# A transformer decoder layer on one core: a new order of all steps, staircase masks, denominators before values, one residual addition on another engine

## The chip, the cores and the metric

The kernel runs on one core of one Trainium2 chip. The metric is the device time of one execution in microseconds (us). The time before is 895.25 us, the median of three runs (895.17 to 895.61). One more execution was profiled; all views shown are of that one.

## The reference, cut to what matters

```python
# x: (16, 256, 256), ctx: (16, 120, 192), float32
x = layernorm(x + attn(x))             # 16 heads of 16, causal, ALiBi slopes
x = layernorm(x + cross(x, ctx))       # 16 heads of 64, 120 keys
x = layernorm(x + tanh(x @ W @ A1 @ A2 + bias))
...
scores = einsum('bhqd,bhkd->bhqk', q, k) * scale + alibi
scores = where(causal, scores, -inf)
out = einsum('bhqk,bhkd->bhqd', softmax(scores), v) @ Wo.T
```

All inputs are float32. The sixteen batch elements are independent of each other.

## The kernel before, in words

One batch element b passes six stages: X (split x into a coarse part "hi" and a rest "lo", project to q and k), A (causal self attention), R (its output projection, residual and layer norm), B (cross attention), S (its output projection, residual and layer norm) and C (feed forward with tanh, residual and layer norm). A product of hi and lo parts is three matmuls. Stages of four batch elements run interleaved: iteration i does X of i+2, A of i+1, R and B of i, S and C of i-1 (`OFFSET`). Iterations go from -2 to 16; 2 to 13 are a loop on the chip, the others are written out. Iteration 14 has no X left, 15 neither X nor A, 16 only S and C.

Within an iteration the order of the steps is written by hand, one list for each engine (lines 50 to 57): `PE_ORDER` for TensorE, `ACT_ORDER` for ScalarE, `DVE_ORDER` for VectorE, `POOL_ORDER` for GpSimd. Each engine goes through its list in order and waits on semaphores, so a step that waits holds up all behind it on that engine. SyncE issues the DMAs in an order of its own, which the change leaves as it is: in an iteration it stores the output of C, moves A's shift row into the stacks, loads the next context and x, writes q and k to memory and reads them back as stacks.

The steps: A.n0 to A.n5 are scores from which VectorE takes each row's maximum (line 930); A.mt transposes the maxima, ScalarE copies them out and a DMA puts them into the stack as the shift row; A.s0 to A.s5 are the scores again, transposed and shifted, that ScalarE exponentiates (line 798); A.o0 and A.o1 are the values (lines 545, 549). R.wo is the projection (line 452). B.x1t transposes the normalised x1 (line 599), B.ck and B.cv project the context's keys and values (452, 594), B.cq0 and B.cq1 the queries (425), B.n0 to B.n3 and B.mt give the maxima (624, 1003, 629), B.s0 to B.s3 the scores (639, 644), exponentiated at line 854, B.o0 to B.o3 the values and, with a column of ones, the denominators (659). For each B.o VectorE transposes the denominators (1009), takes the reciprocal (1011), transposes back (1014) and multiplies (1022); ScalarE and GpSimd split the result (B.h0 to B.h3, lines 843 and 1149, the steps "o_hi" and "o_lo"). S.wo projects it (425). C.x2t transposes the normalised x2 (688), C.ff is the feed forward (425), then come bias (1049), tanh (865), residual and statistics (C.res, lines 892 to 898), normalisation (902). The power for a layer norm's scale is GpSimd's (1117, 1119).

PSUM has two slots for the fills of A, X and R and two for those of B, S and C; a fill takes the slot of the fill before the last of its group and waits for that one's last reader (`slot_free`, `LAST_READER`). After the score matmuls of an A.n or A.s fill, four mask matmuls (line 488) add -1e30 to what is above the diagonal of the diagonal blocks; each contracts over 64 rows, and those of the two row halves j run side by side. `KEEP_BUSY` puts filler matmuls (line 460) ahead of some steps of the first and the last iterations.

Of the kernel before, what the change touches and what calls it, by code (L numbers as in the profile page):

```python
# [90 lines left out]
STEPS = {
    **{f"pe_{stage.lower()}": steps_of(PE_ORDER, stage, PE_PARTS) for stage in OFFSET},
# [8 lines left out]
    "act_b": steps_of(ACT_ORDER, "B", {"cs": "c_hi", "ck": "k_hi0 k_hi1", "x1t": "x_hi", "cq0": "q0_bank0 q0", "cq1": "q1_bank0 q1",  # L101
                            "cv0": "v0", "cv1": "v1", "mt": "mt",
                            "s0": "e0", "s1": "e1", "s2": "e2", "s3": "e3",
                            **{f"h{n}": f"o_hi{n}" for n in range(4)}}),
    "dve_b": steps_of(DVE_ORDER, "B", {"ck": "k_lo0 k_lo1", "x1t": "x_lo", "cq0": "q_lo0_bank0 q_lo0", "cq1": "q_lo1_bank0 q_lo1",
                            **{f"n{n}": f"m{n}" for n in range(4)},
                            **{f"o{n}": f"turn{n} rec{n} den{n} out{n}" for n in range(4)}}),
    "pool_b": steps_of(POOL_ORDER, "B", {"cs": "c_lo", **{f"h{n}": f"o_lo{n}" for n in range(4)}}),
# [7 lines left out]

def build_layer(nc, xT, x, cT, cF, wqT, wkT, wvT, woS, xwq, xwk, xwv, xwo, bo, fwT, fa1, fa2, fb,
# [3 lines left out]
    with ExitStack() as ctx:  # L121
# [297 lines left out]
        def _(pe):  # L419
# [36 lines left out]
            def keep_busy(step, b):  # L456

                spare = ps["B"][1] if b == 0 else ps["A"][1 - FILLS["A"].index("R.wo") % 2]
# [783 lines left out]
```

## Time and profile before

| | us |
|---|---|
| median of 3 runs | 895.25 |
| the profiled execution | 895.92 |
| its span, first to last instruction | 894.1 |
| TensorE busy in the span | 839.3 |
| VectorE busy | 626.6 |
| ScalarE busy | 362.9 |
| GpSimd busy | 196.1 |

In the profile PE is TensorE, PEld its weight loads, DVE VectorE, ACT ScalarE, POOL GpSimd, SP SyncE; L488 is line 488 of the kernel before. Busy time of PE is modelled from the matmuls' starts and lengths and overlaps; the distance from one start to the next tells what a group of matmuls costs. An arrow in brackets after an idle time names what ended it.

### The profile page before, as it was taken

To read this page: it belongs to the slowest core of one execution; us is meant where nothing else is said; L and a number is where in the kernel's file an instruction comes from. 1 tells how busy PE (TensorE), PEld (TensorE's weight loads), DVE (VectorE), ACT (ScalarE), POOL (GpSimd) and SP (SyncE) were. 2 spreads that over 40 slices of the span, in tenths; PEclk is the share of its full clock that TensorE was granted. 3 is DMA by queue.
4 is the path that set the end of the run, shared out by engine and by line. 5 is a ranking of instruction groups with operands and counts; after the bars stand their busy time and mean duration, and the time that the engine had idled before them with its cause. 6 is when DMAs were issued, how large, how long until landed. Compare 5 with 4: busy or idle time off the path is not lost.

```text
span 894.1 us, 24271 instructions
## 1 busy us (share of the span) xinstructions
PE 839.3 (94%) x9297; PEld 696.3 (78%) x9297; DVE 626.6 (70%) x1170; ACT 362.9 (41%) x588; POOL 196.1 (22%) x220
## 2 busy tenths in 40 slices
PE   6779999999999999999999999999999999999996
PEld 5548787877878788787878788797878878786865
DVE  3356686877768687777868687786868777686553
ACT  3324436243443525343452624344352434435230
POOL 2421221303122130303222130312213031212211
PEclk9779999999999999999999999999999999999998
DMA  5660404022040403114040412304040220400000
GB/s 175 229 186 11 141 25 131 23 85 80 12 139 24 139 12 107 56 24 127 24 139 12 126 36 61 102 12 139 24 138 13 87 76 15 126 26 11 13 1 12
DMA packets 64365, 65.28 MB, mean 73 GB/s; under 512 B 6982, under 2 KB 60390, under 8 KB 63974
## 3 DMA queue, kind: packets, MB, share of 16 engines
q1 hardware_dynamic: 64332, 64.81, 24.0%
q8 instruction: 24, 0.39, 0.2%
q14 instruction: 9, 0.07, 0.0%
HBM read 43.53 MB, written 20.97 MB: 72 GB/s over the span
## 4 chain that ended last, share of the span: by engine, by line
PE 57%; DVE 19%; issue 9%; ACT 8%; DMA 3%; SPq 3%; DVEq 1%; POOL 0%; ACTq 0%; POOLq 0%
PE ps_B L425 17%; PE ps_A L425 8%; PE ps_B L659 6%; DVE nmax L930 5%; DVE r L892 3%; PE ps_A L545 3%; PE ps_B L639 3%; ACT p_old L798 3%; PE ps_A L536 3%; PE ps_A L488 2%; PE ps_B L594 2%; DMA q_st<-shift 2%; ACT p_x L854 2%; PE ps_B L452 2%; PE ps_A L516 2%
## 5 line engine op out<-in xcount | busy, mean ns | idle before, releaser
L1149 POOL TENSOR_TENSOR cq_lo<-x,cq_hi 128x512 fp32r<-128x512 f32 x32 | 41.1, 1285 | 417.5 <-ACT cq_hi L843 417.5
L930 DVE TENSOR_REDUCE nmax<-ps_A 128x4 f32<-128x1024 f32 (+1 forms) x96 | 114.1, 1217 | 15.1 <-PE ps_A L488 12.8
L824 ACT COPY cv<-ps_B 120x512 f32<-120x512 f32 x32 | 18.7, 586 | 165.8 <-PE ps_B L594 165.8
L488 PE MATMUL ps_A<-mask_b,ident_b 64*128 64x256 bf16 (+2 forms) x768 | 77.8, 281 | 0.0
L1003 DVE TENSOR_REDUCE nmax_x<-ps_B 128x8 f32<-128x960 f32 x64 | 71.2, 1152 | 8.8 <-PE ps_B L624 8.8
L854 ACT ACTIVATE p_x<-ps_B 120x1024 f32<-120x1024 f32 x64 | 64.5, 1026 | 27.5 <-PE ps_B L644 27.5
L659 PE MATMUL ps_B<-p_x,cv 120*32 120x256 f32 x1024 | 68.1, 383 | 7.7 <-ACT p_x L854 7.7
L425 PE MATMUL ps_B<-x_hi,w_xq_hi 128*128 128x256 f32 x256 | 74.4, 291 | 0.0
L425 PE MATMUL ps_B<-w_xo_hi,cq_hi 128*128 128x256 f32 x256 | 73.5, 287 | 0.9 <-POOL cq_lo L1149 0.8
L1009 DVE STREAM_TRANSPOSE turned<-ps_B 128x256 f32<-128x256 f32 x64 | 28.6, 447 | 62.5 <-PE ps_B L659 62.2
L798 ACT ACTIVATE p_old<-ps_A 128x1024 f32<-128x1024 f32 x64 | 63.7, 1021 | 20.8 <-PE ps_A L488 20.8
L425 PE MATMUL ps_B<-w_xo_hi,cq_lo 128*128 128x256 f32 x256 | 71.9, 281 | 0.0
L425 PE MATMUL ps_B<-w_xo_lo,cq_hi 128*128 128x256 f32 x256 | 71.9, 281 | 0.0
L425 PE MATMUL ps_B<-x_hi,w_xq_lo 128*128 128x256 f32 x256 | 71.5, 279 | 0.0
L425 PE MATMUL ps_B<-x_lo,w_xq_hi 128*128 128x256 f32 x256 | 71.4, 279 | 0.0
L839 ACT CAST cq_hi<-ps_B 128x512 fp32r<-128x512 f32 x64 | 37.5, 586 | 71.5 <-PE ps_B L425 71.5
L536 PE MATMUL ps_A<-q_st,k_st 51*128 51x128 f32 (+1 forms) x512 | 50.5, 300 | 11.6 <-ACT p_old L798 5.0
L452 PE MATMUL ps_B<-c_T,w_xk 96*128 96x120 f32 x512 | 59.8, 275 | 0.3 <-DVE h_f L1049 0.3
L991 DVE TENSOR_TENSOR cq_lo<-ps_B,cq_hi 128x512 fp32r<-128x512 f32 x64 | 42.9, 688 | 24.5 <-ACT cq_hi L839 24.4
L452 PEld LDWEIGHTS ps_B<-c_T,w_xk 96*128 96x128 f32 x512 | 58.4, 192 | 0.6 <-DVE h_f L1049 0.6
L516 PE MATMUL ps_A<-k_st,q_st 50*128 50x256 f32 (+1 forms) x512 | 53.6, 310 | 5.4 <-DMA k_st<-scr_k 3.9
L536 PEld LDWEIGHTS ps_A<-q_st,k_st 51*128 51x128 f32 x512 | 37.4, 191 | 23.2 <-ACT p_old L798 7.4
(151 smaller groups left out, 2229.9 us busy)
## 6 DMA issues: line engine op xcount, KB each, us to landing
q_st<-scr_q SPq DMA_DIRECT2D x64, 128.0 KB, 2.5
k_st<-scr_k SPq DMA_DIRECT2D x64, 128.0 KB, 2.5
x_T<-in_xT SPq DMA_DIRECT2D x16, 256.0 KB, 3.2
scr_q<-q_hi SPq DMA_DIRECT2D x16, 256.0 KB, 3.3
scr_q<-q_lo SPq DMA_DIRECT2D x16, 256.0 KB, 3.5
scr_k<-k_hi SPq DMA_DIRECT2D x16, 256.0 KB, 3.6
scr_k<-k_lo SPq DMA_DIRECT2D x16, 256.0 KB, 3.8
q_st<-scr_q SPq DMA_DIRECT2D x64, 64.0 KB, 2.5
```

What stands on the lines that cost most here:

```text
L425: mm = nc.tensor.matmul(dst, lhs(a, k), rhs(c, k), start=(first and n == 0), stop=(last and n == 3 * len(ks) - 1))
L452: mm = nc.tensor.matmul(dst, lhs(k), rhs(k), start=(first and k == ks[0]), stop=(last and k == ks[-1]))
L488: mm = nc.tensor.matmul(diag, ident_b[rows, part, :], mask_b[rows, which, part, 0:per, sub], start=False, stop=True, skip_group_check=True)
L516: nc.tensor.matmul(S[:, j, i * keys:(i + 1) * keys], q_st[rows, m, qt], k_st[rows, m, 0:keys], start=(i == 0), stop=True, skip_group_check ...
L536: nc.tensor.matmul(S[:, j, i * nq:(i + 1) * nq], k_st[rows, m, keys], q_st[rows, m, qs], start=(i == 0), stop=True, skip_group_check=True)
L659: mm = nc.tensor.matmul(dst, wt, p_x[0:NK, n % 2, 2 * (j % 2) + j // 2, :], start=True, stop=True, tile_position=(0, SLOT * j))
L798: nc.scalar.activation(dst, S[:].rearrange("p k c -> p (k c)"), ACT.Exp, scale=HD ** -0.5).then_inc(s, 1)
L854: nc.scalar.activation(p_x[0:NK, n % 2].rearrange("p j c -> p (j c)"), S[0:NK].rearrange("p k c -> p (k c)"), ACT.Exp, scale=DX ** -0.5).t ...
L930: nc.vector.tensor_reduce(dst, src, AX.X, ALU.max, negate=True).then_inc(s, 1)
L991: nc.vector.tensor_tensor(lo, S[:, bank, :], hi.bitcast(F32), ALU.subtract).then_inc(s, 1)
L1003: nc.vector.tensor_reduce(nmax_x[:, t, 8 * half_:8 * half_ + 8].rearrange("p (i j) -> p j i", j=2), S[:, :, 0:4 * NK].rearrange("p j (i c) ...
L1149: nc.gpsimd.tensor_tensor(lo, o_raw[n % 2][:], hi.bitcast(F32), ALU.subtract).then_inc(sems["pool_b"], 1)
```

## The change

- All four orders are new. On TensorE S.wo stands ahead of A.n0, A.n1 behind A.v, B.x1t ahead of A.n2, B.mt ahead of B.cv1, A.o1 ahead of B.o3. VectorE, ScalarE and GpSimd have orders to go with it.
- The last full iteration (15) has own orders (`LAST_PE` and so on), and the functions that find slots and semaphore values take them into account. The fillers are set anew: 35 in place of 63 in the last two iterations.
- Masks: the product of an identity and a mask, whose two parts covered all and half of the columns, becomes a product of a staircase and a diagonal of -1e30, with both parts half the columns.
- A B.o fill does the denominators (part 2) first and signals them on their own ("d0" to "d3"); VectorE starts its transpose on that signal and waits for the values ahead of the multiplication.
- S.wo takes the eight blocks of its input in three parts (4, 2, 2) behind o_lo1, o_lo2 and o_lo3, in place of two (6, 2).
- The residual addition of C goes from VectorE to GpSimd; GpSimd's layer norm power for C becomes a step of its own (C.var).
- The split of x2 gets buffers of its own, where it shared those of x1.

```diff
-PE_ORDER = ("A.n0 S.wo R.wo A.n1 B.cv0 C.x2t A.v C.ff A.n2 A.n3 B.x1t B.ck A.n4 A.n5 B.cq0 A.mt B.cq1 B.n0 A.s0 "
-            "A.s1 B.n1 A.s2 B.n2 B.n3 X.qk B.cv1 B.mt A.o0 B.s0 B.s1 A.s3 B.o0 B.o1 A.s4 B.s2 A.s5 B.s3 B.o2 B.o3 "
-            "A.o1").split()
-ACT_ORDER = ("B.cs B.cv0 C.x2t A.v C.ff X.x B.x1t B.ck B.cq0 A.mt B.cq1 A.s0 A.s1 A.s2 X.qk B.cv1 B.mt B.s0 B.s1 "
+PE_ORDER = ("S.wo A.n0 R.wo B.cv0 C.x2t A.v A.n1 C.ff B.x1t A.n2 A.n3 B.ck A.n4 A.n5 B.cq0 A.mt B.cq1 B.n0 A.s0 "
+            "A.s1 B.n1 A.s2 B.n2 B.n3 X.qk B.mt B.cv1 A.o0 B.s0 B.s1 A.s3 B.o0 B.o1 A.s4 B.s2 A.s5 B.s3 B.o2 A.o1 "
+            "B.o3").split()
+ACT_ORDER = ("B.cs B.cv0 C.x2t A.v B.x1t X.x C.ff B.ck A.mt B.cq0 B.cq1 A.s0 A.s1 A.s2 X.qk B.cv1 B.mt B.s0 B.s1 "
              "A.s3 B.h0 A.s4 B.s2 B.h1 A.s5 B.s3 B.h2 B.h3").split()
-DVE_ORDER = ("A.n0 S.wo R.wo S.xn A.n1 C.x2t R.xn C.ff A.n2 A.n3 C.res B.x1t B.ck A.n4 A.n5 C.nrm B.cq0 B.cq1 B.n0 "
+DVE_ORDER = ("S.wo A.n0 S.xn R.wo C.x2t R.xn A.n1 C.ff A.n2 A.n3 C.res B.x1t B.ck A.n4 A.n5 C.nrm B.cq0 B.cq1 B.n0 "
              "B.n1 B.n2 B.n3 X.qk A.o0 B.o0 B.o1 B.o2 B.o3 A.o1").split()
-POOL_ORDER = ("B.cs S.wo R.wo R.xn X.x C.res B.h0 B.h1 B.h2 B.h3").split()
+POOL_ORDER = ("B.cs S.wo R.wo C.res C.var X.x R.xn B.h0 B.h1 B.h2 B.h3").split()
+LAST_PE = ("S.wo R.wo B.ck B.x1t C.x2t B.cv0 B.cq0 C.ff B.n0 B.cq1 B.n1 B.n2 B.n3 B.cv1 B.mt B.s0 B.s1 B.o0 B.o1 B.s2 B.s3 B.o2 B.o3").split()
...
-KEEP_BUSY = {("X.qk", 0): 34, ("C.x2t", 14): 6, ("C.ff", 14): 6, ("B.n2", 15): 2, ("B.n3", 15): 4, ("B.s0", 15): 5,
-             ("B.s2", 15): 4, ("B.s3", 15): 3, ("S.wo", 15): 11, ("C.x2t", 15): 15, ("C.ff", 15): 7}
+KEEP_BUSY = {("X.qk", 0): 34, ("B.n2", 15): 4, ("B.n3", 15): 2, ("B.cv1", 15): 2, ("B.s0", 15): 4, ("B.s3", 15): 3,
+             ("C.x2t", 15): 14, ("C.ff", 15): 6}
...
-        x2_hi, x2_lo = x1_hi, x1_lo
+        x2_hi = sb("x2_hi", [P, KD, T], F32R)
+        x2_lo = sb("x2_lo", [P, KD, T], F32R)
...
-                    sub = slice(P // 2, P) if (which, part) == (0, 1) else slice(0, P // 2) if (which, part) == (1, 0) \
-                        else slice(0, P)
...
-                        diag = S[:, j, :].rearrange("p (i c) -> p i c", i=per)[:, :, at_ + sub.start:at_ + sub.stop]
-                        mm = nc.tensor.matmul(diag, ident_b[rows, part, :], mask_b[rows, which, part, 0:per, sub],
+                        diag = S[:, j, :].rearrange("p (i c) -> p i c", i=per)[:, :, at_ + part * P // 2:at_ + (part + 1) * P // 2]
+                        mm = nc.tensor.matmul(diag, stair_b[rows, which, part, :], minus_b[rows, 0:per, :],
...
-                    for part in range(3):
+                    for part in (2, 0, 1):
...
+                        if part == 2:
+                            mm.then_inc(sems["pe_b"], 1)
...
-                    for ks, ready in ((range(0, 6), "o_lo2"), (range(6, 8), "o_lo3")):
+                    for ks, ready in ((range(0, 4), "o_lo1"), (range(4, 6), "o_lo2"), (range(6, 8), "o_lo3")):
...
-                    if again:
-                        wait(act, "pe_c", b - 1, "ff")
...
-                    wait(dve, "pe_b", b, fill)
+                    wait(dve, "pe_b", b, f"d{n}")
...
+                    wait(dve, "pe_b", b, fill)
...
-                    wait(dve, "act_c", b, "tanh")
-                    layer_stats(r2, h_f[:], x2, st2, mv2, "dve_c", b)
+                    wait(dve, "pool_c", b, "add")
+                    layer_stats(r2, st2, mv2, "dve_c", b)
...
+                    wait(pool, "act_c", b, "tanh")
+                    nc.gpsimd.tensor_tensor(r2[:], h_f[:], x2[:], ALU.add).then_inc(sems["pool_c"], 1)
+                elif fill == "var":
```

## Rows read from the trace of the kernel before

**Rows 1.** The page's first part: span; busy time, share and instructions by engine.
```profile
span 894.1 us, 24271 instructions
...
PE 839.3 (94%) x9297; PEld 696.3 (78%) x9297; DVE 626.6 (70%) x1170; ACT 362.9 (41%) x588; POOL 196.1 (22%) x220
```

**Rows 2.** Busy time by stretch, then clock and DMA: a loop iteration; iteration 14's dip.
```profile
461.10:512.50 51.40, 49.84 (x576) 41.72 (x574) 38.65 (x72) 21.86 (x38) 11.32 (x13) 1.00 0.23 72
...
804.00:806.40 2.40, 1.59 (x29) 1.42 (x27) 2.01 (x3) 1.62 (x2) 0.00 (x0) 1.00 0.00 0
806.40:810.00 3.60, 3.60 (x19) 2.05 (x23) 1.00 (x1) 1.20 (x3) 0.00 (x0) 0.54 0.08 19
```

**Rows 3.** Waits of TensorE in that iteration (us in total, times, longest).
```profile
PE ps_B L659 <- ACT p_x L854: 0.5, 1, 0.5
PE ps_B L688 <- DVE x L902: 0.4, 1, 0.4
PE ps_A L536 <- ACT p_old L798: 0.3, 1, 0.3
PE ps_A L536 <- DMA q_st<-shift: 0.2, 1, 0.2
```

**Rows 4.** Timeline of TensorE (start, length): masks of A.n0, A.n2, A.s0; S.wo, R.wo.
```profile
466.34 0.50 PE L488 MATMUL ps_A<-mask_b,ident_b 64*128 64x512 bf16 x4
466.77 0.39 PE L425 MATMUL ps_B<-w_xo_hi,cq_hi 128*128 128x256 f32 x1
...
472.56 1.89 PE L452 MATMUL ps_A<-w_o,o_s 128*128 128x256 f32 x8
...
481.20 0.34 PE L488 MATMUL ps_A<-mask_b,ident_b 64*128 64x256 bf16 x4
481.35 0.48 PE L516 MATMUL ps_A<-k_st,q_st 50*128 50x256 f32 x4
...
494.42 0.34 PE L488 MATMUL ps_A<-mask_b,ident_b 64*128 64x128 bf16 x4
494.52 0.48 PE L536 MATMUL ps_A<-q_st,k_st 51*128 51x256 f32 x4
```

**Rows 5.** Timelines of TensorE, VectorE and GpSimd around C.x2t.
```profile
475.31 0.49 PE L594 MATMUL ps_B<-w_xv_hi,c_hi 128*120 128x512 f32 x1
...
477.19 0.66 PE L688 MATMUL ps_B<-ident,x 128*128 128x128 f32 x4 [0.44 <-DVE x L902]
...
476.39 0.74 DVE L902 TENSOR_SCALAR x<-r,mv,rs 128x256 f32<-128x256 f32 x2
...
475.10 0.71 POOL L1119 TENSOR_TENSOR rs<-ve,half 128x2 f32<-128x2 f32 x1
```

**Rows 6.** Timelines around the B.o fills: VectorE, TensorE, GpSimd.
```profile
507.63 0.45 DVE L1009 STREAM_TRANSPOSE turned<-ps_B 128x256 f32<-128x256 f32 x1 [0.80 <-PE ps_B L659]
...
509.57 0.38 PE L639 MATMUL ps_B<-cq_hi,ck_hi 64*120 64x256 f32 x2
...
514.50 1.07 PE L659 MATMUL ps_B<-p_x,cv 120*32 120x256 f32 x16 [0.50 <-ACT p_x L854]
...
515.79 0.65 PE L545 MATMUL ps_A<-p_old,v_s 128*32 128x256 f32 x8
...
518.78 1.29 POOL L1149 TENSOR_TENSOR cq_lo<-h_f,cq_hi 128x512 fp32r<-128x512 f32 x1 [0.71 <-ACT cq_hi L843]
```

**Rows 7.** Timelines of VectorE and TensorE: C's addition, the maxima of A.n4 and A.n5, A.mt.
```profile
483.93 0.98 DVE L892 TENSOR_TENSOR r<-h_f,x 128x512 f32<-128x512 f32 x1
...
487.66 2.35 DVE L930 TENSOR_REDUCE nmax<-ps_A 128x4 f32<-128x1024 f32 x2
...
490.10 0.38 PE L522 MATMUL ps_A<-ident,nmax 128*16 128x128 f32 x2
```

**Rows 8.** A.n1 ahead of the loop (timeline); the fillers after iteration 14 (by line).
```profile
24.81 1.12 PE L516 MATMUL ps_A<-k_st,q_st 50*128 50x128 f32 x8 [2.11 <-DMA k_st<-scr_k]
...
L460 PE MATMUL ps_A<-w_q_hi 128*128 128x512 f32 x63 | 16.9, 405 | 0.0
```

More of the change, by code:

```diff
@@ L88, with cross_steps @@
 PE_PARTS = {**{s[2:]: s[2:] for s in PE_ORDER}, **{s: f"{s}_bank0 {s}" for s in BY_BANK}}
+CROSS_PARTS = {**PE_PARTS, **{f"o{n}": f"d{n} o{n}" for n in range(4)}}
+def cross_steps(pe, act, dve, pool):
+    return {
+        "pe_b": steps_of(pe, "B", CROSS_PARTS),
+        "act_b": steps_of(act, "B", {"cs": "c_hi", "ck": "k_hi0 k_hi1", "x1t": "x_hi", "cq0": "q0_bank0 q0", "cq1": "q1_bank0 q1",
+                                "cv0": "v0", "cv1": "v1", "mt": "mt",
+                                "s0": "e0", "s1": "e1", "s2": "e2", "s3": "e3",
+                                **{f"h{n}": f"o_hi{n}" for n in range(4)}}),
+        "dve_b": steps_of(dve, "B", {"ck": "k_lo0 k_lo1", "x1t": "x_lo", "cq0": "q_lo0_bank0 q_lo0", "cq1": "q_lo1_bank0 q_lo1",
+                                **{f"n{n}": f"m{n}" for n in range(4)},
+                                **{f"o{n}": f"turn{n} rec{n} den{n} out{n}" for n in range(4)}}),
+        "pool_b": steps_of(pool, "B", {"cs": "c_lo", **{f"h{n}": f"o_lo{n}" for n in range(4)}}),
+    }
 STEPS = {
-    **{f"pe_{stage.lower()}": steps_of(PE_ORDER, stage, PE_PARTS) for stage in OFFSET},
+    **{f"pe_{stage.lower()}": steps_of(PE_ORDER, stage, PE_PARTS) for stage in OFFSET if stage != "B"},
     "act_x": steps_of(ACT_ORDER, "X", {"x": "x_hi", "qk": "q_hi k_hi"}),
@@ L100 @@
     "pool_r": "veps rstd x1b".split(),
[L101 to L108, printed above, removed]
+    **cross_steps(PE_ORDER, ACT_ORDER, DVE_ORDER, POOL_ORDER),
     "dve_s": "add stat0 stat1 aggr0 aggr1 norm0 norm1".split(),
@@ L134, in slot @@
             pool = "A" if st in SLOTS_OF["A"] else "B"
-            return ps[pool][FILLS[pool].index(f"{st}.{fill}") % 2]
+            return ps[pool][FILLS[last_iteration[0]][pool].index(f"{st}.{fill}") % 2]
         def pair(name, shape):
@@ L239, in at @@
         def at(name, b, step):
-            return b * len(STEPS[name]) + STEPS[name].index(step) + 1
+            steps = LAST_STEPS.get(name, STEPS[name]) if isinstance(b, int) and b == NB - 1 else STEPS[name]
+            return b * len(steps) + steps.index(step) + 1
         def wait(eng, name, b, step):
@@ L272, in nothing, with run_iterations @@
             pass
-        def run_iterations(eng, order, before={}, **stages):
+        def run_iterations(eng, order, last, before={}, **stages):
             def iteration(i):
-                for step in order:
+                last_iteration[0] = isinstance(i, int) and i == NB - 1
+                for step in last if last_iteration[0] else order:
                     b = i + OFFSET[step[0]]
@@ L430, in slot_free @@
             def slot_free(st, fill, b):
-                fills = FILLS["A" if st in SLOTS_OF["A"] else "B"]
-                pos, i = fills.index(f"{st}.{fill}"), b - OFFSET[st]
+                pool = "A" if st in SLOTS_OF["A"] else "B"
+                i = b - OFFSET[st]
+                fills = FILLS[last_iteration[0]][pool]
+                pos = fills.index(f"{st}.{fill}")
                 for _ in range(2 * len(fills)):
@@ L437, in slot_free @@
                     if pos < 0:
-                        pos, i = pos + len(fills), i - 1
+                        i = i - 1
+                        fills = FILLS[isinstance(i, int) and i == NB - 1][pool]
+                        pos += len(fills)
                     before = i + OFFSET[fills[pos][0]]
@@ L456, in keep_busy @@
             def keep_busy(step, b):
[L458 removed]
+                spare = ps["B"][1] if b == 0 else ps["A"][1 - FILLS[1]["A"].index("R.wo") % 2]
                 for _ in range(KEEP_BUSY[step, b]):
@@ L882, in value_weights, with add_skip, layer_stats @@
                 nc.scalar.copy(w_xv[0][:].rearrange("p k n -> p (k n)"), xv_raw).then_inc(xv_split, 1)
-            run_iterations(act, ACT_ORDER, {-1: other_weights}, X=x_step, A=a, R=nothing, B=b_, S=nothing, C=c_)
+            run_iterations(act, ACT_ORDER, LAST_ACT, {-1: other_weights}, X=x_step, A=a, R=nothing, B=b_, S=nothing, C=c_)
         @block.vector
         def _(dve):
-            def layer_stats(res, S, skip, stats, mv, name, b):
+            def add_skip(res, S, skip, name, b):
+                nc.vector.tensor_tensor(res[:], S, skip[:], ALU.add).then_inc(sems[name], 1)
+                wait(dve, name, b, "add")
+            def layer_stats(res, stats, mv, name, b):
                 s = sems[name]
-                nc.vector.tensor_tensor(res[:], S, skip[:], ALU.add).then_inc(s, 1)
-                wait(dve, name, b, "add")
                 for t in range(NT):
@@ L966, in r_ @@
                     dve.wait_ge(ld_x, 16 * b + 16)
-                    layer_stats(r1, slot("R", fill)[:, :, 0:D], x_n, st1, mv1, "dve_r", b)
+                    add_skip(r1, slot("R", fill)[:, :, 0:D], x_n, "dve_r", b)
+                    layer_stats(r1, st1, mv1, "dve_r", b)
                 elif fill == "xn":
@@ L1029, in s_ @@
                     wait(dve, "pool_r", b, "x1b")
-                    layer_stats(r2, slot("S", fill)[:, :, 0:D], x1b, st2, mv2, "dve_s", b)
+                    add_skip(r2, slot("S", fill)[:, :, 0:D], x1b, "dve_s", b)
+                    layer_stats(r2, st2, mv2, "dve_s", b)
                 elif fill == "xn":
@@ L1209 @@
     xwo = np.asarray(L0_xattn_Wo).reshape(4, 4, 2, SLOT, D).transpose(0, 2, 1, 3, 4)
-    mask = np.where(np.stack([k <= q, q <= k], 1), 0.0, -1e30).astype(np.float32)
-    mask = np.tile(mask.reshape(2, P // 2, 2, P).transpose(1, 2, 0, 3).reshape(P // 2, 4 * P), (2, 1))
+    row = np.arange(P)[:, None, None] % (P // 2) + P // 2 * np.arange(2)[None, :, None]
+    mask = np.stack([np.arange(P) < row, np.arange(P) > row], 1).reshape(P, 4 * P).astype(np.float32)
     eye = np.eye(P, dtype=np.float32)
-    eyes = np.tile(eye.reshape(2, P // 2, P).transpose(1, 0, 2).reshape(P // 2, 2 * P), (2, 1))
+    minus = np.where(q % (P // 2) == np.arange(P // 2)[None, :], -1e30, 0.0).astype(np.float32)
     slopes = np.array([(2.0 ** (-8.0 / H)) ** i for i in range(1, H + 1)], np.float32)
@@ L1231 @@
         "fb": np.asarray(L0_ffn_bias),
-        "ident_in": np.concatenate([eye, in_even, 1 - in_even, eyes], 1), "mask_in": mask, "alibi_in": aug,
+        "ident_in": np.concatenate([eye, in_even, 1 - in_even, minus], 1), "mask_in": mask, "alibi_in": aug,
     }
```

34 lines of the change are left out of this document (19 added, 15 removed).

## The prediction, made before the change was run

> **What bounds the kernel now.** I read the page's first part, then busy time by stretch, then TensorE's waits, then the timelines around each wait. TensorE is busy for 839.3 of 894.1 us [rows 1]. In the loop one iteration (one batch element through all stages) takes 51.40 us; TensorE is busy for 49.84 us of it at the full granted clock (1.00, the 2.4 GHz level), and VectorE, the next, for 38.65 [rows 2]. The iterations around it look alike. TensorE's idle time in one iteration has four causes with names, 0.5, 0.4, 0.3 and 0.2 us, 1.4 us together [rows 3]. So there are two ways to be faster: fewer columns on TensorE, or those waits filled with other work. Nothing else bounds: what VectorE, ScalarE or GpSimd gain is worth something only where TensorE waits for them.
>
> **Masks, part by part.** Each of the twelve score fills of a batch ends with four mask matmuls, two for each half of the rows; the two halves run side by side, so a fill has two pairs in a row. Before, one pair covers all columns of the diagonal blocks and the other half of them (512 and 256 columns for the four fills with four blocks, 256 and 128 for the eight with two). After, both cover half. In the A.n fills the long pair is first, in the A.s fills second. A.n0's masks take 0.43 us from their start to the next fill's (466.34 to 466.77) [rows 4]. In A.n2 (first pair 256) the next fill starts 0.15 us after the masks' start, in A.s0 (first pair 128, second 256) 0.10 us after (481.20 to 481.35, 494.42 to 494.52) [rows 4], and the four score matmuls that follow take 0.48 us in both. So a first pair of half the length is worth 0.05 us, and twice that, 0.11, in A.n0 and A.n1, whose pair is twice as long; a second pair of half the length shows nothing, as the next fill's weights have to be brought in anyway. That is 2 x 0.11 + 4 x 0.05 = 0.43 us a batch from the A.n fills, nothing from the A.s fills. Ends: 0.2 (half of that stays hidden) and, if the shorter pair counted in all twelve fills, 4 x 0.11 + 8 x 0.05 = 0.84.
> By a page of the Trainium skill, TensorE: Matmul & The Clock Gate (section Back-to-back issue gap), a matmul's distance to the next is its columns over 2.4 GHz plus some 2.5 ns, so that each pair shortened by 256 or 128 columns would give 0.107 or 0.053 us: 4 x 0.107 + 8 x 0.053 = 0.85 us a batch. The rows follow that in the A.n fills and not in the A.s fills.
>
> **S.wo, A.n0 and the wait for C.x2t.** C.x2t starts 1.88 us after B.cv0 (475.31 to 477.19) [rows 5], 0.44 of it named as waiting for the normalised x2 (S.xn). VectorE did R.wo's addition and statistics first and S.xn only at 476.39, though GpSimd's result for it (pow, 475.10 plus 0.71) was there at 475.81 [rows 5]. After, VectorE does A.n0's reduction in front of S.xn and R.wo behind it, so S.xn starts about as soon as GpSimd is done, some 0.5 us earlier against the end of S.wo. TensorE has A.n0, R.wo and B.cv0 in that time, where it had R.wo, A.n1 and B.cv0: as long. I take 0.40 us a batch, nearest to the wait in the row; ends 0 and 0.6.
>
> **Cross attention: denominators first.** A B.o fill is three groups of matmuls (two of values, one of ones). VectorE's first transpose needs the ones alone, and came last: it idled 0.80 us until 507.63 for B.o0 [rows 6]. With the ones first its inputs are there two thirds of a fill earlier, and VectorE is free from 507.63 - 0.80 = 506.83 on, so it starts almost that much, 0.78 us, earlier. B.s2, which follows the output's last read, started at 509.57 [rows 6]; TensorE has A.s4's matmuls in front of it, which take most of that time, so I count 0.17 of the 0.78 there, and at B.s3, one output further, about 0.2 more. ScalarE's exponentials follow from it, and the wait of 0.50 us of B.o3 for the last one (at 514.50) [rows 6] goes, as A.o1's matmuls move in front of B.o3. Sum 0.17 + 0.2 + 0.5 = 0.87; I take 0.85, ends 0.4 and 1.2.
> What would come late next: S.wo now follows B.o3 at once and is read in three parts, behind the second, third and fourth o_lo. B.o3's o_lo ended at 518.78 + 1.29 = 520.07 [rows 6], some 5.6 us after that fill's start at 514.50, and 0.87 us (two groups of matmuls) less with the ones first; S.wo's last part begins after B.o3 (514.50 to 515.79, 1.29 us) and 36 of S.wo's 48 matmuls (466.77 to 472.56, 5.79 us for all, 4.3 for 36) [rows 4, 6], so it is some 0.9 us too late to wait. Nothing lost.
>
> **Orders of the small steps.** A.mt in front of B.cq0 on ScalarE brings the shift row out one copy sooner; the wait for it is 0.2 us [rows 3], but SyncE stores the output of the iteration before just ahead, so I take 0.10. The wait for A.s2's buffer (0.3) stays: it is A.s0's exponential. B.mt in front of B.cv1 while ScalarE still takes B.cv1 first makes its shift row later by a transpose pair: -0.05.
>
> **Residual on GpSimd.** VectorE loses an addition of 0.98 us (at 483.93) [rows 7]; GpSimd gains one, 1.29 us for a subtraction of the same shape (at 518.78) [rows 6]. ScalarE also puts two copies in front of the tanh. VectorE's program is in order: behind C.res stand B.x1t, B.ck, A.n4 and A.n5, whose maxima A.mt waits for. That chain ended at 487.66 + 2.35 = 490.01, and A.mt began at 490.10 [rows 7]: no slack. After, the chain loses 0.98 us of work, and gains idle time in front of R.xn and of C.res, so that it ends about when TensorE's part does. I charge 0.10 us; ends 0 and 0.8 (GpSimd's whole addition less the half that a wait shows anyway). On GpSimd the moves of X.x and R.xn behind C.res delay only x_lo, read by X.qk more than ten fills later, SyncE's next load of x behind it, and x1b, read in the next iteration: nothing. Own buffers for x2's split remove a wait that C.ff, ahead in TensorE's order, had met anyway: nothing.
> A rule of the Trainium skill that speaks against this edit stands in the GPSIMD Engine Reference (section 4.1 Engine selection): two-input elementwise work belongs on VectorE, being about twice as slow on GpSimd. The two rows here, 0.98 and 1.29, agree in sign and not in size. By the rule the addition would take 1.96, 0.67 us more than I count.
>
> **Head and tail.** Before the loop TensorE waited 2.11 us for the second half of the stacks at A.n1 [rows 8]; A.v now stands in front of A.n1. A.v must itself wait for A.n0's buffer, so I take 1.5; ends 0 and 2.1. The smaller set of constants lies in that wait too: nothing. In the last two iterations 63 filler matmuls, 16.9 us, keep TensorE's clock up where it has nothing to do [rows 8]; the change has 35, 28 fewer, 28 x 16.9 / 63 = 7.5 us. The last full iteration's own orders (context keys and transposes in front, no second wait between the outputs, S.wo in three parts) make that time unneeded rather than empty. Against it, the last residual lies bare: 1.29 less the 0.98 at least. I take 7.5 less 1.0 of new waits and 1.0 for the residual's detour: 5.5; ends -0.6 and 7.
>
> **Sum.** 0.43 + 0.40 + 0.85 + 0.10 - 0.05 - 0.10 = 1.63, say 1.6 us an iteration, for the fifteen from 0 to 14: 24.0. With 1.5 and 5.5: 31.0 us. The profiled execution took 895.92 us (span 894.1 and 1.8 around it), 0.67 over the median 895.25: 895.9 - 31.0 = 864.9, on the median's scale 864.2, so 864.
>
> **Rivals.**
> 1. VectorE becomes the bound at A.mt (0.22). C.res comes 0.8 us late, the upper end above; all that follows on VectorE, and A.mt, is later by it. 15 x 0.8 = 12: 876. For it: the slack of 0.09 us [rows 7]. Against: 0.98 us of its work goes. By the Trainium skill's factor of two (GPSIMD Engine Reference, 4.1) the delay would be 0.67 us and the time 874.
> 2. Every removed mask column counts (0.12): 15 x (0.84 - 0.43) = 6.2 better, 858. Against it the equal 0.48 us of rows 4.
> 3. The tail gives nothing (0.06), as the fillers hid waits that stay: 5.5 worse, 870.
> 4. Slower (0.05). A new wait at A.mt so long that the clock falls. In the one iteration without X.qk TensorE was busy for 1.59 of 2.40 us, and in the next 3.60 us the granted clock was 0.54, near the 1.2 GHz level [rows 2]; the loop has no such stretch now. A wait of 1.1 us and 1.7 us for half of a 3.6 us stretch cost 2.8 us an iteration against 1.6: 15 x 1.2 = 18, less 7 of head and tail, 11 slower: 906. It decides from 2.1 us an iteration on. Against it: the chain to A.mt loses more work than it gains.
>
> **Numbers.** The forecast has 0.55. The range 855 to 877 takes in rivals 1 to 3 and the unknown costs: 0.6 us a batch more with the head's upper end gives 855, 0.8 us less with some tail lost 877. Faster by over 0.2% (1.8 us, about what a measurement of this kernel can tell from no change): 0.93; within it 0.02; slower 0.05.
>
> **What would show it.** Right: an iteration of about 49.8 us; no wait of B.o3 for an exponential, none or 0.1 us at C.x2t; masks in A.n fills shorter, A.s fills as long as before; the first transpose of B.o0 without VectorE's idle 0.8. Wrong: a wait of A.mt for VectorE's maxima, of S.wo for o_lo, of B.s0 for its shift row, or a granted clock under 1.00 inside the loop. If the iteration stays above 51 us, the walk through the waits is wrong.

## The result, and the profile after

The changed kernel took 854.28 us (median of four runs, 853.10 to 855.28) beside 895.21 for the kernel before on the same chip: ratio 0.9542, 95% interval 0.9517 to 0.9566. The profiled execution took 854.37 us, 41.5 less than that of before; the forecast had 31.0 less (864 us, with 855 as the lower end of its range). The page's first part, to be held against [rows 1]:

```profile
span 852.3 us, 24298 instructions
...
PE 813.0 (95%) x9269; PEld 687.6 (81%) x9269; DVE 611.6 (72%) x1151; ACT 364.5 (43%) x588; POOL 213.5 (25%) x236
```

Busy time by stretch (columns as in [rows 2]): one iteration of the loop from S.wo's start to the next S.wo's, iteration 14, and iteration 15.

```profile
495.51:544.49 48.98, 48.60 (x579) 41.47 (x575) 37.73 (x72) 21.96 (x36) 12.35 (x15) 1.00 0.24 74
740.41:789.48 49.07, 47.22 (x555) 39.34 (x551) 36.05 (x70) 20.24 (x33) 11.29 (x14) 0.97 0.06 18
789.48:830.38 40.90, 39.16 (x379) 32.42 (x375) 26.20 (x55) 13.20 (x22) 9.22 (x12) 1.00 0.02 8
```

An iteration takes 48.98 us where it took 51.40 [rows 2]: 2.42 less, and 1.6 were forecast. From the first S.wo to that of iteration 15 there are fourteen iterations: 718.96 us before (106.55 to 825.51), 685.64 after (103.84 to 789.48), 33.3 less, where 14 x 1.6 = 22.4 were forecast. All ahead of the first S.wo gave 2.7, 0.9 of it only because S.wo no longer stands behind A.n0 (forecast 1.5 for the head and 1.6 for iteration 0). All from the last of these S.wo to the end gave 5.8 (68.6 to 62.8; forecast 5.5). So the loop alone holds the miss.

TensorE's waits in that iteration, to be held against [rows 3]: of four named ones a single one is left.

```profile
PE ps_A L559 <- ACT p_old L823: 0.3, 1, 0.3
```

Its timeline, with the masks of A.n0, A.n2 and A.s0 (L511), C.x2t (L713), A.mt (L545) and of the cross section A.s4's masks, B.s2, B.o2, A.o1 and B.o3 (S.wo follows at 544.49):

```profile
501.88 0.40 PE L511 MATMUL ps_A<-minus_b,stair_b 64*128 64x256 bf16 x4
502.21 1.99 PE L477 MATMUL ps_A<-w_o,o_s 128*128 128x256 f32 x8
...
504.98 0.39 PE L617 MATMUL ps_B<-w_xv_hi,c_lo 128*120 128x512 f32 x1
505.48 0.66 PE L713 MATMUL ps_B<-ident,x 128*128 128x128 f32 x4
...
510.66 0.29 PE L511 MATMUL ps_A<-minus_b,stair_b 64*128 64x128 bf16 x4
510.76 0.48 PE L539 MATMUL ps_A<-k_st,q_st 50*128 50x256 f32 x4
...
518.96 0.38 PE L545 MATMUL ps_A<-ident,nmax 128*16 128x128 f32 x2
...
523.09 0.29 PE L511 MATMUL ps_A<-minus_b,stair_b 64*128 64x128 bf16 x4
523.18 0.48 PE L559 MATMUL ps_A<-q_st,k_st 51*128 51x256 f32 x4
...
537.67 0.29 PE L511 MATMUL ps_A<-minus_b,stair_b 64*128 64x128 bf16 x4
537.77 0.36 PE L662 MATMUL ps_B<-cq_hi,ck_hi 64*120 64x256 f32 x2
...
540.45 0.64 PE L682 MATMUL ps_B<-p_x,ones 120*32 120x256 f32 x8
540.91 1.05 PE L682 MATMUL ps_B<-p_x,cv 120*32 120x256 f32 x16
541.77 0.62 PE L568 MATMUL ps_A<-p_old,v_s 128*32 128x256 f32 x8
...
543.08 0.62 PE L682 MATMUL ps_B<-p_x,ones 120*32 120x256 f32 x8
```

From start to start: A.n0's masks take 0.33 us (0.43 before), A.n2's 0.10 (0.15), A.s0's 0.09 (0.10) [rows 4]. B.s2 starts 0.10 us behind A.s4's masks; in the trace before these started at 509.13 and B.s2 at 509.57 [rows 6], 0.44 behind. B.o3 (543.08) stands without an arrow. So does C.x2t, but some 0.26 us of its wait are left: it starts 0.50 us behind B.cv0's last group (504.98 to 505.48), where the same group in front is followed after 0.24 (504.74 to 504.98), and the normalised x2 it reads (S.xn, below) is done at 504.68 + 0.74 = 505.42.

VectorE and GpSimd, to be held against [rows 5, 7]: S.xn, C's residual on GpSimd, C's statistics, the last two maxima, C's normalisation.

```profile
504.68 0.74 DVE L927 TENSOR_SCALAR x<-r,mv,rs 128x256 f32<-128x256 f32 x2
...
513.43 0.75 DVE L920 BATCH_NORM_STATS2 st<-r 128x6 f32<-128x256 f32 x2
...
516.34 2.35 DVE L955 TENSOR_REDUCE nmax<-ps_A 128x4 f32<-128x1024 f32 x2
518.60 0.73 DVE L927 TENSOR_SCALAR h_f<-r,mv,rs 128x256 f32<-128x256 f32 x2
```

```profile
512.13 1.26 POOL L1186 TENSOR_TENSOR r<-h_f,x 128x512 f32<-128x512 f32 x1 [3.87 <-ACT h_f L888]
```

VectorE waits 0.08 us ahead of the statistics (A.n3's maxima end at 513.35); they begin 0.04 us after GpSimd's end at 513.39. The maxima end at 518.69 and A.mt starts at 518.96: 0.27 us of slack, where there were 0.09 [rows 7].

### The profile page after: what moved, and what is told of

Read it like the earlier page. It is cut to its first block, busy times and chain, and to the rows that moved or that the text cites. A ratio compares the mean times of both kernels' runs of the same rounds, so it can differ in the third digit from the quotient of the medians.

```text
span 852.3 us, 24298 instructions
## 1 busy us (share of the span) xinstructions
PE 813.0 (95%) x9269; PEld 687.6 (81%) x9269; DVE 611.6 (72%) x1151; ACT 364.5 (43%) x588; POOL 213.5 (25%) x236
## 4 chain that ended last, share of the span: by engine, by line
PE 84%; DVE 6%; ACT 2%; issue 2%; POOL 2%; SPq 1%; DMA 1%; DVEq 0%; POOLq 0%
PE ps_B L446 25%; PE ps_B L682 10%; PE ps_A L446 8%; PE ps_B L477 7%; PE ps_B L662 6%; PE ps_A L559 4%; PE ps_A L539 4%; PE ps_A L568 4%; PE ps_B L617 3%; PE ps_A L511 3%; PE ps_B L647 2%; PE ps_B L667 2%; PE ps_A L572 2%; ACT p_old L823 2%; POOL rs L1146 1%
## 5 line engine op out<-in xcount | busy, mean ns | idle before, releaser
L511 PE MATMUL ps_A<-minus_b,stair_b 64*128 64x128 bf16 (+1 forms) x768 | 63.2, 242 | 0.0
L539 PE MATMUL ps_A<-k_st,q_st 50*128 50x256 f32 (+1 forms) x512 | 51.5, 307 | 3.6 <-DMA k_st<-scr_k 2.2
L446 PEld LDWEIGHTS ps_B<-w_xo_hi,cq_hi 128*128 128x128 f32 x256 | 48.2, 188 | 6.6 <-issue 4.9
```

Source lines behind the costliest of these rows:

```text
L446: mm = nc.tensor.matmul(dst, lhs(a, k), rhs(c, k), start=(first and n == 0), stop=(last and n == 3 * len(ks) - 1))
L511: mm = nc.tensor.matmul(diag, stair_b[rows, which, part, :], minus_b[rows, 0:per, :], start=False, stop=True, skip_group_check=True)
L539: nc.tensor.matmul(S[:, j, i * keys:(i + 1) * keys], q_st[rows, m, qt], k_st[rows, m, 0:keys], start=(i == 0), stop=True, skip_group_check ...
```

## The experiments

A period is the distance from one S.wo to the next inside the loop. Times are medians.

**1. The masks alone, and the old masks put back.** First in the kernel before:

```diff
-diag = ...[:, :, at_ + sub.start:at_ + sub.stop]
-mm = nc.tensor.matmul(diag, ident_b[...], mask_b[...], ...)
+diag = ...[:, :, at_ + part * P // 2:at_ + (part + 1) * P // 2]
+mm = nc.tensor.matmul(diag, stair_b[...], minus_b[...], ...)
```

> The kernel before with the staircase masks alone (half the columns in both pairs; fewer setup copies). Theory of the waits: the A.n fills get 0.1 us shorter where the blocks are four and 0.05 where they are two, 0.41 us an iteration, the A.s fills stay as they are; 6 to 7 us faster in all, an iteration near 51.0 us. Rival, the columns: all twelve fills get shorter, 0.84 us an iteration, 12 to 14 us faster.

Measured: 892.17 us, ratio 0.9979 (0.9966 to 0.9991); period 51.11, 0.29 less. TensorE's waits in one iteration of it, one of five:

```profile
PE ps_B L685 <- DVE x L899: 0.5, 1, 0.5
```

The A.n fills got as much shorter as forecast, but C.x2t's wait for VectorE grew from 0.4 [rows 3] to 0.5: in the old order VectorE's chain takes part of the gain back. The time fell by 2.6 us and not by the 6 to 7 expected, nor by 15 x 0.29 = 4.4. In the profiled execution iteration 15 took 50.34 us at a granted clock of 0.93, where the kernel before took 47.29 at 1.00, so that the periods (at 1.00) tell more here than the times. Then the changed kernel with the old masks (the same lines, the other way round):

> The changed kernel with the masks of before (identity times mask, all and half of the columns). Theory of the waits: 0.41 us an iteration slower in the A.n fills, 6 to 7 us in all, 861. Rival, the columns: 12 to 14 us slower, 867.

Measured: 861.15 us, ratio 0.9627 (0.9611 to 0.9643); period 49.45, 0.47 more. In the new order the masks are worth 0.47 us, where 0.43 was forecast, and the rival in which every column counts (0.84) falls.

**2. Denominators first, alone, and values first in the changed kernel.** In the kernel before, with the signal of its own:

```diff
-                    for part in range(3):
+                    for part in (2, 0, 1):
...
+                        if part == 2:
+                            mm.then_inc(sems["pe_b"], 1)
...
```

> The kernel before with the denominators first in each B.o fill and a signal of their own, nothing else. Theory of the waits: VectorE's idle 0.8 us at B.o0 goes, A.s4 and A.s5 lose some 0.35 and 0.2 us behind them (their long last steps of 0.37 and 0.23 us become 0.03), the exponentials come earlier and B.o3's wait of 0.5 us shrinks or goes: 0.7 to 1.1 us an iteration, 10 to 16 us faster. Rival, the columns: what got shorter in A.s4 and A.s5 was their second mask pair, so that the denominators alone give the 0.37 us of the prediction's first two terms at most, 5 to 6 us faster.

Measured: 886.75 us, ratio 0.9916 (0.9898 to 0.9934); period 50.94, 0.46 less. The 8.0 us lie between the two forecasts (10 to 16, and 5 to 6): the waits behind the denominators went, as the theory had it, and B.o3's did not. Its timeline of TensorE at A.s4's masks, B.s2 and B.o3:

```profile
502.82 0.34 PE L489 MATMUL ps_A<-mask_b,ident_b 64*128 64x128 bf16 x4
502.92 0.36 PE L640 MATMUL ps_B<-cq_hi,ck_hi 64*120 64x256 f32 x2
...
507.74 0.64 PE L660 MATMUL ps_B<-p_x,ones 120*32 120x256 f32 x8 [0.53 <-ACT p_x L857]
```

B.s2 comes 0.10 us behind the masks in place of 0.44, all of its wait gone, by the denominators alone and with the old masks. B.o3's wait is still 0.53: what it waits for came earlier, and so did B.o3. Values first in the changed kernel:

> The changed kernel with the values first and the denominators last in each B.o fill, one signal at the end. Theory of the waits: A.s4 and A.s5 get their waits back, 0.5 to 0.6 us an iteration; B.o3 does not wait, since A.o1 stands in front of it; S.wo has 0.9 us to spare for its last part and loses nothing: 8 to 10 us slower. Rival, the columns: with the short masks these fills stay short, under 4 us slower.

Measured: 863.27 us, ratio 0.9652 (0.9636 to 0.9669); period 49.57, 0.59 more, with 0.44 us again between A.s4's masks and B.s2:

```profile
543.45 0.29 PE L511 MATMUL ps_A<-minus_b,stair_b 64*128 64x128 bf16 x4
543.89 0.38 PE L662 MATMUL ps_B<-cq_hi,ck_hi 64*120 64x256 f32 x2 [0.16 <-DVE x L1046]
```

The wait that this row names is 0.16, and the distance grew by 0.34.

**3. B.o3 ahead of A.o1 again.**

```diff
-... B.s3 B.o2 A.o1 B.o3
+... B.s3 B.o2 B.o3 A.o1
```

> The changed kernel with A.o1 behind B.o3 again; nothing else differs. Theory (the swap alone removed B.o3's wait for the last exponential, since in the run with denominators first alone that wait stayed): the distance from B.o2 to the end of B.o3 grows back by 0.5 to 0.65 us an iteration, with a named wait of 0.5 us on the exponential; 15 x 0.5 to 0.65 = 8 to 10 us over 854.3, so 862 to 864. Rival (the wait had gone with the earlier denominators, which in the changed kernel bring the exponential 0.35 us sooner): 0.15 us an iteration, 2 to 3 us, 856 to 857.

Measured: 866.99 us, ratio 0.9701 (0.9672 to 0.9730); period 49.82, 0.84 more. TensorE's timeline (two rows of B.o2, then B.o3):

```profile
548.72 0.64 PE L682 MATMUL ps_B<-p_x,ones 120*32 120x256 f32 x8
549.17 1.05 PE L682 MATMUL ps_B<-p_x,cv 120*32 120x256 f32 x16
550.86 0.64 PE L682 MATMUL ps_B<-p_x,ones 120*32 120x256 f32 x8 [0.64 <-ACT p_x L877]
```

The theory's direction and mechanism hold, its upper end is passed by a quarter. The rival, that the earlier denominators had removed the wait, falls: this one swap is the dearest part of the change. From B.o2's values to B.o3 there are 1.69 us (549.17 to 550.86); in the changed kernel the same group is followed after 0.86 (540.91 to 541.77): a wait of 0.83.

**4. C's residual on VectorE again.**

```diff
-                    wait(dve, "pool_c", b, "add")
+                    wait(dve, "act_c", b, "tanh")
+                    add_skip(r2, h_f[:], x2, "dve_c", b)
...
-                    nc.gpsimd.tensor_tensor(r2[:], h_f[:], x2[:], ALU.add).then_inc(sems["pool_c"], 1)
```

> The changed kernel with C's residual addition on VectorE again, in C.res, nothing of it on GpSimd. Theory: VectorE's chain from A.n3's maxima to those of A.n5 (no idle time in the changed kernel's trace) gets 0.98 us longer and loses the 0.08 us for which it now waits for GpSimd; 0.27 us of slack ahead of A.mt takes part, so A.mt starts 0.6 us later in each iteration: 15 x 0.6 = 9, less about 0.5 to 1 in the tail where the addition lies bare: 862 to 863, with a wait at A.mt for VectorE. Rival (the addition is free on either engine, as the charge of 0.10 us in the forecast says, with VectorE's idle time taking it up): 853 to 855.

Measured: 859.51 us, ratio 0.9603 (0.9568 to 0.9637); period 49.23, 0.25 more. Both forecasts missed: not 0.6, and not nothing. TensorE waits for the shift row again:

```profile
PE ps_A L559 <- DMA q_st<-shift: 0.2, 1, 0.2
```

VectorE's rows by line, of the kernel before and of this one, say in part why it is not 0.6:

```profile
L892 DVE TENSOR_TENSOR r<-h_f,x 128x512 f32<-128x512 f32 x16 | 14.7, 921 | 1.4 <-ACT h_f L865 1.4
```

```profile
L913 DVE TENSOR_TENSOR r<-h_f,x 128x512 f32<-128x512 f32 x16 | 10.9, 682 | 0.7 <-ACT h_f L888 0.7
```

The same addition takes 0.68 us here, not 0.98. Counted from S.wo's start (495.51 in the changed kernel, 498.74 here), the statistics begin 0.55 us later (17.92 to 18.47, from 513.43 and 517.21). The maxima of A.n5 end only 0.34 later (23.18 to 23.52), for the theory's chain was not free of idle time: in the changed kernel the two subtractions of ck_lo take 1.41 us, as the second waits for ScalarE's ck_hi (ready at 515.73), and 1.21 here. A.mt, behind a slack of 0.27, starts 0.13 later (23.45 to 23.58), and A.s0, with the wait for the shift row, 0.35 (27.23 to 27.58). The period shows 0.25 of that.

**5. A.mt's copy behind B.cq0 again on ScalarE.**

```diff
-... B.ck A.mt B.cq0 B.cq1 A.s0
+... B.ck B.cq0 A.mt B.cq1 A.s0
```

> The changed kernel with ScalarE's copy of A.mt behind both halves of B.cq0 again, as in the kernel before; nothing else differs. Theory (the shift row comes out one copy sooner by this order, and that is part of why the stretch from B.n0 to X.qk got 0.28 us shorter): the copy starts 0.5 to 0.7 us after its place in the changed kernel (0.49 us behind A.mt's start now), the named wait of A.s0 for the shift row comes back and grows by 0.2 to 0.5 us an iteration: 3 to 8 us, 857 to 862. Rival (the stretch got shorter for A.mt's earlier start and SyncE's store alone; the copy's order is hidden by SyncE's 0.41 us for the store ahead of the shift row): under 0.1 us an iteration, 854 to 855.5.

Measured: 854.58 us, ratio 0.9550 (0.9525 to 0.9575); period 48.97, the same. The rival holds. SyncE's queue says why, in the changed kernel and in this one:

```profile
519.50 0.41 SPq L372 DMA_DIRECT2D out<-h_f  x1
520.07 1.35 SPq L368 DMA_DIRECT2D q_st<-shift  x2
```

```profile
519.65 0.41 SPq L372 DMA_DIRECT2D out<-h_f  x1
520.22 1.35 SPq L368 DMA_DIRECT2D q_st<-shift  x2
```

The shift row follows the store of the iteration before by 0.57 us in both, and both stand 0.15 us later here only because the whole iteration does (A.mt 519.11, not 518.96). The store waits for VectorE's normalisation (from 518.60 on), which stands behind the maxima of A.n5. So the shift row is late by VectorE's chain, and what ended that wait is C's residual on GpSimd (experiment 4 brings it back), not ScalarE's order.

**6. TensorE's first fills in the order of before.**

```diff
-PE_ORDER = ("S.wo A.n0 R.wo B.cv0 C.x2t A.v A.n1 C.ff ...
+PE_ORDER = ("A.n0 S.wo R.wo A.n1 B.cv0 C.x2t A.v C.ff ...
-DVE_ORDER = ("S.wo A.n0 S.xn R.wo C.x2t R.xn A.n1 C.ff ...
+DVE_ORDER = ("A.n0 S.wo R.wo S.xn A.n1 C.x2t R.xn C.ff ...
```

> The changed kernel with TensorE's first fills in the order of before (A.n0 S.wo R.wo A.n1 B.cv0 C.x2t A.v C.ff) and VectorE's to match (A.n0 S.wo R.wo S.xn A.n1 C.x2t R.xn C.ff). Theory: C.x2t waits 0.4 to 0.6 us more for the normalised x2 in each iteration, 15 x 0.5 = 7.5, and the head loses the 1.5 us of A.v in front of A.n1: 9, so 862 to 864. Rival (the order of these steps gave nothing; the stretch from S.wo to B.ck got shorter because C.ff and B.x1t moved): 854 to 857.

Measured: 859.48 us, ratio 0.9608 (0.9579 to 0.9638); period 49.47, 0.49 more, with C.x2t's wait named 0.53 us again. That is the theory's loop term, 15 x 0.49 = 7.4; the profiled span is 7.7 longer (860.0 to 852.3), so next to nothing is left for its 1.5 us of the head. The median lies 5.2 over the changed kernel's, between the two forecasts.

**7. No orders of its own for iteration 15,** with the fillers of before.

```diff
-LAST_PE = ("S.wo R.wo B.ck B.x1t C.x2t ...
+LAST_PE = [s for s in PE_ORDER if s[0] not in "AX"]
... (LAST_ACT, LAST_DVE and LAST_POOL in the same way; KEEP_BUSY as before)
```

> The changed kernel with iteration 15 in the orders of the loop (the steps of X and A left out of them), and the fillers of before. Theory (own orders make the fillers' time unneeded): the tail from the last S.wo of the loop on, 62.8 us in the changed kernel and 68.6 before, goes back to 67 to 69; 859 to 861. Rival (the tail's 5.8 us come from the S.wo in three parts, the denominators first and the fewer fillers, not from the order): under 2 us of it comes back, 854 to 856.

Measured: 864.00 us, ratio 0.9664 (0.9633 to 0.9695). The tail from iteration 15's S.wo is 73.9 us, not 62.8 and not the 67 to 69 expected. Iteration 15 by stretch, a part of it, and its longest wait of TensorE:

```profile
787.58:839.58 52.00, 49.02 (x405) 39.80 (x402) 28.14 (x58) 14.27 (x23) 11.95 (x15) 0.90 0.02 6
814.70:825.00 10.30, 8.95 (x36) 6.29 (x38) 2.97 (x3) 1.20 (x3) 0.00 (x0) 0.50 0.01 2
```

```profile
PE ps_B L652 <- DVE nmax_x L1029: 1.4, 1, 1.4
```

It is 11.1 us longer than with its own orders and their fillers (40.90), 4.7 longer than in the kernel before (47.29). With X.qk gone, B.mt stands right behind B.n3 in the loop's new order and waits for its maxima. Some 4 to 5 of the 11.1 us are the clock's: behind a wait of 0.81 us ahead of B.n1 (at 813.28) it falls to 0.50, the 1.2 GHz level, for 10.3 us, where the other two kernels have 1.00 in all of this iteration. TensorE is busy for 8.95 of these 10.3 us; at twice the clock that would be half, 4.5 us less (an estimate from this row). The run also has the 41 fillers of before in this stretch, in place of 15; order and fillers were not undone apart.

**8. The orders alone:** old masks, values first and the residual on VectorE together (the diffs of 1, 2 and 4).

> The changed kernel with the masks of before, the values ahead of the denominators on one signal and C's residual addition on VectorE: the new orders (the last iteration's too), S.wo in three parts and x2's own buffers are left. Theory (the parts add up, as each single undoing of them cost 0.47, 0.59 and 0.25 us an iteration): period 48.98 + 1.31 = 50.3 us, time 854.3 + 6.9 + 9.0 + 5.2 = 875 (873 to 878). Rival (a part is worth only what it gave alone in the kernel before, masks 0.29 and denominators 0.46 us an iteration, and the residual nothing more once the other two are gone): period 49.7, time 866 to 869.

Measured: 872.40 us, ratio 0.976 (0.969 to 0.983); period 50.21. The three parts add up to 1.23 us an iteration, of 1.31 for them one by one, so the period adds up as the theory had it, and the rival falls. The new orders, S.wo in three parts and x2's buffers hold the other 51.40 - 50.21 = 1.19.

**9. Filling the waits that are left.** B.n2 ahead of A.s2:

```diff
-A.s1 B.n1 A.s2 B.n2 B.n3
+A.s1 B.n1 B.n2 A.s2 B.n3
```

> The changed kernel with B.n2 ahead of A.s2 on TensorE (B.n1 B.n2 A.s2 B.n3 in place of B.n1 A.s2 B.n2 B.n3). Theory: A.s2's wait of 0.3 us for A.s0's exponential, the only one of that kind that is left, is filled by B.n2, whose buffer is free by then; 0.3 to 0.4 us an iteration, so 48.6 us a period and 848 to 850. Rival: B.n2, one fill earlier, waits itself for VectorE's maxima of B.n0, or the exponential of A.s2, later by a fill, holds up ScalarE's copies of X.qk; nothing gained, 853 to 856.

Measured: 856.42 us, ratio 0.9548 (0.9508 to 0.9588), no faster than the changed kernel; period 49.06. A.s2's wait is gone and B.n2 has one of 0.4 us, for B.n0's maxima: the rival.

```profile
477.05 0.66 PE L647 MATMUL ps_B<-ck_hi,cq_hi 64*128 64x120 f32 x8 [0.43 <-DVE nmax_x L1029]
```

With A.n1 ahead of C.x2t as well (`B.cv0 A.n1 C.x2t A.v C.ff`):

> The changed kernel with B.n2 ahead of A.s2, and with A.n1 ahead of C.x2t in place of behind A.v. Theory: the 0.27 us for which C.x2t still waits for the normalised x2 are filled by A.n1 as well; another 0.25 us an iteration, so 4 us under the run with B.n2 moved alone, 844 to 847. Rival: with A.v alone between C.x2t and C.ff, C.ff waits for VectorE's lo part of x2, which stands behind R.wo's statistics and so can't come earlier; the wait only moves, 848 to 851 (or what the run with B.n2 alone gives).

Measured: 857.47 us, ratio 0.9556 (0.9516 to 0.9595); period 49.13. C.x2t no longer waits; the fill behind B.x1t comes 0.18 us later instead. Nothing run here beats the changed kernel.

## Why the forecast had the sign and most of the mechanism right, and the size wrong

Microseconds an iteration, by the forecast's terms:

| term | forecast | undone in the changed kernel |
|---|---|---|
| masks | 0.43 | 0.47 |
| S.wo, A.n0 and C.x2t's wait | 0.40 | 0.49 |
| cross attention, denominators first | 0.17 + 0.2 | 0.59 |
| cross attention, A.o1 ahead of B.o3 | 0.5 | 0.84 |
| orders of small steps: A.mt on ScalarE | 0.10 | 0.0 |
| residual on GpSimd | -0.10 | 0.25 |
| B.mt ahead of B.cv1 | -0.05 | not run alone |
| sum | 1.6 | 2.6 (the undoings overlap; in the trace 2.42) |

- **The step that failed is the size of the cross term.** It had 0.87, taken as 0.85 with 1.2 as the upper end; the two undoings give 1.43, and the stretch from A.s3's start to the end of A.o1 and B.o3 got 1.33 shorter (505.54 to 517.24 before, 534.12 to 544.49 after). The forecast took the length of B.o3's wait from its arrow, and at B.s2, which has no arrow, it counted 0.17. An arrow counts from the modelled end of the matmuls in front, and that end lies behind the time at which the next could start (540.91 + 1.05 = 541.96, and A.o1 starts at 541.77). The distance from start to start is the honest measure. From A.s4's masks to B.s2 it is 0.44 us, against 0.10 behind the same masks elsewhere: a wait of 0.34, which an arrow in experiment 2 calls 0.16. At B.o3 the arrow said 0.50; from start to start the wait was 0.68, since B.o2's last group (513.39) is followed by B.o3 after 1.11 us, and the same group of B.o3 (515.36) by A.o1 after 0.43 [rows 6]:

```profile
513.33 1.03 ACT L854 ACTIVATE p_x<-ps_B 120x1024 f32<-120x1024 f32 x1
513.39 0.61 PE L659 MATMUL ps_B<-p_x,ones 120*32 120x256 f32 x8
```

  Nearly all of the other 0.16 of the swap's 0.84 is a wait that grew. By the forecast the exponentials follow from the earlier denominators. But the last one, above, ended 1.86 us behind B.o2's start (514.36 and 512.50), and in experiment 3, with the denominators first, 2.00 behind it (550.72 and 548.72), so that B.o3 waits 0.83 there:

```profile
549.69 1.03 ACT L877 ACTIVATE p_x<-ps_B 120x1024 f32<-120x1024 f32 x1
```

- **The residual had the wrong sign:** a gain of 0.25 in place of a cost of 0.10. "I charge 0.10 us" rested on 0.98 us of VectorE work leaving and on waits in front of C.res taking its place. In the changed trace VectorE waits 0.08 us for GpSimd, its chain ends with 0.27 us of slack, and the shift row, held up by that chain through the store, loses its wait as well. Rival 1 (VectorE the bound at A.mt, 876) fell. By the rule of the Trainium skill's GPSIMD Engine Reference (4.1 Engine selection) the addition should have stayed on VectorE; the trace bears out its factor (1.26 us on GpSimd, 0.68 on VectorE with no other work beside it: 1.85 times), and the edit paid all the same, since GpSimd had the time and VectorE's queue had not.
- **The shift row's 0.10** came true in size or more, for another reason than the one given (experiment 5). The charge of 0.05 for B.mt shows nowhere in the loop as a named wait. In iteration 14, with no X.qk in front of it, B.mt waits 1.68 us for the maxima, where B.cv1 waited 0.81 before. The move wasn't run alone.
- **Masks and S.wo's order** were right to 0.04 and 0.09 us, and the A.s fills stayed as long as they were to 0.01 or 0.02. At C.x2t the arrow of 0.44 again was the smaller measure: from start to start the wait was 0.60 (476.35 to 477.19, less 0.24), and 0.26 of it is left. The rule of the Trainium skill's TensorE: Matmul & The Clock Gate (Back-to-back issue gap), by which 0.85 us were due, is given there for an isolated matmul, and the page adds that in a stream the weight loads set the distance as well. These runs follow it in the A.n fills alone (0.47 in all).
- **The head** gave next to nothing, where 1.5 was taken. A.v fills the wait for the stacks, but behind A.n1 a wait of 1.88 us for a load of the feed forward's factors opens. The product that needs them still starts 1.16 us sooner than before (27.75, not 28.91). It then takes 2.96 us to A.n2 in place of 1.82, as the granted clock is 0.64 there and was 1.00, so A.n2 starts at 30.71 us, as before at 30.73. After, with the stretch of the product by its busy time and clock, and the same stretch before:

```profile
24.98 0.66 PE L539 MATMUL ps_A<-k_st,q_st 50*128 50x128 f32 x8 [0.19 <-DMA k_st<-scr_k]
27.75 3.03 PE L733 MATMUL ps_B<-p_new 128*128 128x256 f32 x8 [1.88 <-DMA den<-in_fa]
27.75:30.71 2.96, 2.96 (x8) 1.96 (x9) 0.00 (x0) 0.00 (x0) 0.00 (x0) 0.64 1.00 334
```

```profile
28.91:30.73 1.82, 1.82 (x10) 1.33 (x8) 0.00 (x0) 0.77 (x4) 0.00 (x0) 1.00 0.92 308
```

- **The tail** was right in sum (5.8 for 5.5), and the rows bear out its reason, that the time of the fillers becomes unneeded rather than empty. Iteration 15 before, then its fillers alone, before and after:

```profile
825.51:872.80 47.29, 45.45 (x401) 36.79 (x402) 27.05 (x57) 13.83 (x23) 9.96 (x12) 1.00 0.02 7
825.51:872.80 47.29, 11.49 (x41) 7.16 (x41) 0.00 (x0) 0.00 (x0) 1.00 0.02 7
789.48:830.38 40.90, 4.80 (x15) 2.43 (x15) 0.00 (x0) 0.00 (x0) 1.00 0.02 8
```

  The fillers fell by 6.7 us and the iteration by 6.4, while TensorE's idle time stayed (47.29 - 45.45 = 1.84 before, 40.90 - 39.16 = 1.74 after). Rival 3 fell, and so did rival 4: the granted clock is 1.00 in the iteration shown. (Rival 4's wait of 1.1 us stands in no row; the row that it starts from has 2.40 - 1.59 = 0.81 [rows 2].) What the own orders are worth without the change of fillers is open (experiment 7).
- Open: what the moves not run alone are worth (B.x1t, B.mt, S.wo in three parts, x2's buffers). The 1.19 us that experiment 8 leaves for all orders are less than the 0.49 and 0.84 that two of the moves cost when undone one by one, so in this sum nothing is left for the others.

## What to carry to other kernels

Size a wait by the distance between the starts of two groups against the same pair where nothing waits; the arrow's time can be half of it. In an in-order queue an operation may pay on a slower engine if the faster one's queue sets a late step, and what stands behind it there, a store and the transfer queued behind that store too, belongs to the price. A wait that is filled by moving one step is a gain only if the step moved has its own inputs by then: swaps that met this gave 0.84 and 0.49 us here, the two that didn't gave nothing.
